# Reordering ScalarE, VectorE and GpSimd work in the attention loop of a fused attention, GRU and linear kernel

## What was changed

No instruction is added or removed; only their order on three engines changes.

GpSimd: at g = 2, i = 2 the inverse root `inverse_rms(3)` moves ahead of `add_tokens(4)`, and `block_sums(g + 6)` (g = 0 and 1) moves from i = 1 to i = 0. ScalarE: the copy to `oT` of the tile before moves ahead of both `round_y` at i = 0; `normalise_tokens(g + 2)` moves ahead of `projection_out(n - 1)` at i = 3; `select_blocks` moves from i = 0 to i = 3 of the group before. VectorE: at i = 0 of groups 1 to 6 the two transposes of the probabilities move ahead of the two `rest_of_y`.

```diff
@@ GpSimd
+                    if i == 2 and g == 2:
+                        inverse_rms(3)
                     if i == 2 and g + 2 < NG:
                         add_tokens(g + 2)
-                    if i == 2 and g == 2:
-                        inverse_rms(3)
...
-                    if i == 1 and g + EARLY < NG:
+                    if i == 0 and g + EARLY < NG:
                         block_sums(g + EARLY)
@@ ScalarE
+                if i == 3 and g + 3 < NG and g != 2:
+                    select_blocks(g + 3)
                 softmax_exp(n, n % 2, 0)
-                if i == 0 and 0 < g < NG - 2:
-                    select_blocks(g + 2)
                 if i == 2 and g + 2 < NG:
                     spread_out(g + 2, 0)
                 softmax_exp(n, n % 2, 1)
-                if i == 0 and 0 < g < NG - 1:
-                    round_y(g + 1, 0)
                 if i == 1 and not last_group:
                     k_chunk(g + 1, 1)
                 if n > 0:
                     attn_out(n - 1)
...
                 if i == 0 and 0 < g < NG - 1:
+                    round_y(g + 1, 0)
                     round_y(g + 1, 1)
...
                 if i == 3 and not last_group:
                     v_half(g + 1, 1)
+                if i == 3 and g + 2 < NG:
+                    normalise_tokens(g + 2)
+                if i == 3 and g == 2:
+                    select_blocks(g + 3)
                 if n - 1 in BY_POOL:
                     projection_out(n - 1)
...
-                if i == 3 and g + 2 < NG:
-                    normalise_tokens(g + 2)
@@ VectorE
                 if n + 1 < NT:
                     softmax_mask(n + 1, (n + 1) % 2)
+                if i == 0 and 0 < g < NG - 1:
+                    transpose_probs(n, n % 2)
                 if i == 0 and g + 1 < NG:
                     rest_of_y(g + 1)
...
-                if i == 0 or g == NG - 1:
+                if n == 0 or g == NG - 1:
                     transpose_probs(n, n % 2)
```

## The program it belongs to

```python
# 1. conditioning: 8 block sums per sequence, keys, softmax over blocks, projection, then a normalisation
keys = rms_norm(block_sums @ Wk.T) * rms_weight
attended = softmax(keys @ q) @ block_sums
y = layer_norm(x + attended @ Wo.T)          # per token, EPS 1e-6
# 2. causal attention with 32 heads of 8 features, and a residual
q, k, v = split(y @ W_attn + b_attn)
x = x + softmax(mask(q @ k.T / sqrt(8)) + alibi) @ v @ W_proj + b_proj
# 3. a GRU over the 32 tokens (h0 = cond), a linear layer, and a residual
h = gru(h0, x)
out = x + h @ (weight * scale_weight).T + bias
```

## Baseline

| | |
|---|---|
| time, median of 3 runs | 432.9 us (432.26 to 433.55) |
| the profiled execution's own time | 432.87 us |
| its span in the profile | 431.1 us |
| PE (TensorE matmul) busy | 402.6 us, 93% |
| DVE (VectorE) busy | 322.7 us, 75% |
| ACT (ScalarE) busy | 227.0 us, 53% |
| POOL (GpSimd) busy | 159.7 us, 37% |
| PE busy from 145 to 170 us | 24.37 of 25 us, granted clock 1.00 |
| longest chain of waits by engine | PE 72%, DVE 8%, ACT 8%, POOL 6%, issue 5% |

### Its profile

How to read it: one execution, slowest core, us unless ns; L and a number is a source line. 1 busy time by engine, 2 the same in 40 slices (tenths; PEclk the granted TensorE clock), 3 DMA queues, 4 the chain that set the end, 5 groups by cost and what they waited for, 6 DMA issues and landing times.

```text
span 431.1 us, 14973 instructions
## 1 busy us (share of the span) xinstructions
PE 402.6 (93%) x6216; PEld 338.8 (79%) x6216; DVE 322.7 (75%) x944; ACT 227.0 (53%) x563; POOL 159.7 (37%) x220
## 2 busy tenths in 40 slices
PE   8899879999889999999996798999999999999994
PEld 6557667777777878687785697999999999999984
DVE  3597887888898989888989465676767676767675
ACT  7254557666575666767654443444444444444331
POOL 7763395695765839475776300000000000000000
PEclk9999999999999999999999899999999999999999
DMA  7952422222222323222221000000000000000001
GB/s 284 395 212 83 121 68 79 83 71 82 94 77 83 96 81 94 78 77 76 64 65 54 3 0 2 0 27 26 24 26 25 26 25 26 27 24 26 25 26 73
DMA packets 33539, 30.46 MB, mean 71 GB/s; under 512 B 3392, under 2 KB 28608, under 8 KB 33472
## 3 DMA queue, kind: packets, MB, share of 16 engines
q1 hardware_dynamic: 33472, 29.51, 20.6%
HBM read 16.92 MB, written 8.39 MB: 59 GB/s over the span
## 4 chain that ended last, share of the span: by engine, by line
PE 72%; DVE 8%; ACT 8%; POOL 6%; issue 5%; DVEq 0%; POOLq 0%; ACTq 0%
PE ps_s L1506 7%; PE ps_t L1506 7%; PE ps_o L1506 7%; PE ps_m L1443 6%; PE ps_s L1579 5%; PE ps_s L1405 5%; PE ps_t L1579 5%; PE ps_a L1579 4%; PE ps_t L1331 4%; PE ps_t L1340 4%; PE ps_m L1579 4%; PE ps_a L1331 3%; PE ps_o L1423 3%; POOL sc L551 3%; ACT y L653 2%
## 5 line engine op out<-in xcount | busy, mean ns | idle before, releaser
L551 POOL TENSOR_TENSOR sc<-masked,mx 128x512 f32<-128x512 f32 x64 | 66.4, 1061 | 65.7 <-DVE mx L1027 65.7
L691 ACT ACTIVATE sc<-sc 128x512 f32<-128x512 f32 x64 | 39.6, 627 | 22.3 <-POOL sc L551 21.9
L1035 DVE STREAM_TRANSPOSE pT<-sc 128x512 f32<-128x512 f32 x64 | 43.0, 694 | 7.2 <-ACT sc L691 7.2
L1019 DVE COPY_PREDICATED masked<-kst,ps_s 128x512 f32<-128x512 int32 x64 | 44.0, 735 | 0.1
L1443 PE MATMUL ps_m<-oT,w_p 128*128 128x128 f32 x256 | 36.0, 285 | 7.6 <-ACT oT L611 7.6
L1443 PEld LDWEIGHTS ps_m<-oT,w_p 128*128 128x128 f32 x256 | 32.9, 195 | 12.6 <-ACT oT L611 11.2
L813 ACT ACTIVATE zg<-ps_t,brz 128x128 f32<-128x128 f32 x64 | 20.1, 365 | 39.6 <-PE ps_t L1506 37.3
L1027 DVE TENSOR_REDUCE mx<-masked 128x16 f32<-128x512 f32 x64 | 40.3, 670 | 0.2
L1405 PE MATMUL ps_s<-kbd,qn 32*32 32x128 f32 x2048 | 37.8, 272 | 1.3 <-issue 1.3
L1165 DVE SCALAR_TENSOR_TENSOR rg<-ps_o,vec,rg 128x128 f32<-128x128 f32 x64 | 19.5, 345 | 24.8 <-PE ps_o L1506 23.9
L1506 PEld LDWEIGHTS ps_s<-hT,w_hh 128*128 128x128 f32 x256 | 33.1, 191 | 5.0 <-DVE hT L1183 2.8
(11 more groups left out here) (170 smaller groups left out, 840.5 us busy)
## 6 DMA issues: line engine op xcount, KB each, us to landing
xf<-in_x_feat SPq DMA_DIRECT2D x8, 512.0 KB, 9.5
kbd<-kn SPq DMA_DIRECT2D x64, 64.0 KB, 2.0
v_dram<-vn SPq DMA_DIRECT2D x16, 256.0 KB, 2.8
vbd<-v_dram SPq DMA_DIRECT2D x64, 64.0 KB, 2.1
out_feat<-ost SPq DMA_DIRECT2D x16, 256.0 KB, 2.0
xg<-in_x_tok SPq DMA_DIRECT2D x24, 128.0 KB, 2.2
xg<-in_x_tok SPq DMA_DIRECT2D x2, 512.0 KB, 8.3
w_qkv<-in_wqkv SPq DMA_DIRECT2D x1, 768.0 KB, 9.8
```

What stands on the lines that cost most here:

```text
L551: nc.gpsimd.tensor_tensor(shifted, kept, m.unsqueeze(2).to_broadcast([P, NH // 2, S]), ALU.subtract).then_inc(sc_sub, 1)
L691: nc.scalar.activation(part, part, ACT.Exp).then_inc(sc_exp, 1)
L1019: nc.vector.copy_predicated(kept, keep.unsqueeze(1).to_broadcast([P, NH // 2, S]), ps_s[:, h * 512:(h + 1) * 512].rearrange("p (h k) -> p ...
L1035: nc.vector.transpose(pT[:, cols], sc[:, p, cols]).then_inc(pt_out, 1)
```

## A guess before measuring

The prediction took TensorE to bound the attention loop. Its terms, 1.4 + 0.2 + 1.0 = 2.6 us, less a little for stalls that return later, gave 430.7 us, with a range of 429.0 to 432.6.

## Measured

New time over old: 0.9953, so close to no change.

| | before | after |
|---|---|---|
| time, median of 5 runs | 433.09 us (432.26 to 433.68) | 430.56 us (429.6 to 432.75) |
| ratio of the times | | 0.9953, 95% interval 0.993 to 0.9975 |
| the profiled execution's own time | 432.87 us | 431.93 us |
| its span | 431.1 us | 430.1 us |
| PE busy | 402.6 us | 402.5 us |

The change makes the kernel faster by about 2.5 us, with five executions on each side. The profiled execution after is one of its slower ones and shows only 1 us of that. The two traces, one for each kernel, are read for where stalls came and went, and the medians for how much a part is worth.

A forecast was written before the change was run, and what follows sets the result against it.

The forecast's parts named there:

- the three terms: Attention loop: 1.4 us in groups 3 to 6, 0.2 us in groups 1 and 2, 1.0 us for the inverse root.
- TensorE bounds the loop, so only its stalls can be taken back.: Attention loop, 145 to 170 us: TensorE is busy 24.37 of 25 us, so only its few stalls can be won.
- Once the copy goes first the projection starts about 0.5 us earlier.: Groups 3 to 6, i = 0: four projection waits for oT, 2.2 us in sum; each projection starts about 0.5 us earlier.
- The transposes of the probabilities in VectorE's idle time give 0.1 to 0.2 us per group: At i = 0: VectorE's idle 1.04 us takes the transposes, probabilities are ready when the keys end, 0.1 to 0.2 us.
- Part is given back, and 0.35 us per group stays.: Groups 3 to 6: later rounding and remainder leave the keys some 0.2 us; 0.35 us in all for each group.
- 0.1 us each for groups 1 and 2.: Groups 1 and 2, which show no wait for the copy to oT: a gain of 0.1 us each.
- The wait for `cs` goes with the root first, 1.0 us.: At g = 2: the wait for cs, behind 2.6 us of token additions, should go with the root first, 1.0 us.
- The block sums give nothing.: GpSimd at i = 0: the block sums, 2.3 us, fit into 2.63 us of idle time and give nothing.
- The way to slower: Remainders of y queue behind transposes, keys stall about 0.4 us in six groups, 434.5 us; slower by over 0.3%: chance 0.08.

## Review

### Why the forecast time was met for the wrong reasons

The forecast was 430.7 us, 2.6 us faster in terms: 1.4 us in four groups and 0.2 us in two, mainly for ScalarE's copy to `oT` going first, 1.0 us for the inverse root going first, nothing from the block sums. The kernel took 430.56 us against 433.09 us before. The time was met by luck: none of the three terms is what brought it.

**The main cause of the measured gain is VectorE's reordering (the transposes of the probabilities ahead of the remainder of y), and in it the part in groups 5 and 6.** With that reordering alone the kernel took 429.65 us against 432.43 before; with it in groups 5 and 6 alone 430.02 against 433.13; with all of the change but it 432.54 against 432.43. What goes in those groups are three stalls of TensorE in the middle of the scores, at 183.88, 209.45 and 214.25 us of the kernel before. The profile books 0.53, 0.52 and 0.21 us of them as idle; from the start of one matmul to the start of the next they are 0.80, 0.79 and 0.48 us, 2.07 us in all, and TensorE leads by 2.1 us behind them. They are waits of TensorE for its own code, as far as the traces can tell: when 20 matmul records more were put at the start of the kernel, the two stalls of this kind that remained stood 20 records earlier in the program, behind the same count of records (4,128 in both, and 596 against 595), and all 22 such stalls of the eight traces stand at places that are whole multiples of about 126 records apart, 2.3 to 3.1 us behind the start of a 16 KB instruction packet.

The medians give 2.8 us (VectorE's reordering alone) and 3.1 us (in groups 5 and 6 alone), and the stalls 2.1 us of that. The rest goes with TensorE's granted clock, which fell to half for 3.4 us, mostly at the change from attention to GRU, in fewer executions: its mean was 0.997 or more, which leaves no room for such a fall, in 7 of 11 and 4 of 6 executions, and in 1 of 41 before. Among the executions below that the gain is 1.7 and 1.9 us. Why is not shown. In the whole change none of the five executions reached 0.997, so its 2.5 us do not come from this.

How the transposes act on the code is argued from the traces and not shown by a run. TensorE's sequencer stands at probabilities times values until the transposes are in, at 180.22 us before. The next instruction packet starts at 181.4, and TensorE resumes in the scores at 183.88, 2.5 us after that start. With the reordering in groups 5 and 6 alone the transposes are in at 177.9, the packet starts at 180.3, and the scores (182.75) run without a stall. The Trainium skill (Runtime: NRT & Kernel Launch, Instruction fetch mechanics) has the sequencer fetch code in 16 KiB blocks of 256 instructions on its own queue while it executes. The trace agrees with the block: 49 packets of 16 KB, and places about 126 matmul records apart, each with its weight load, 252 instructions. The Trainium skill, in the same section, calls the cost of crossing a block mostly hidden. That holds for most packets here, since the kernel before has four such stalls in the loop; where it does not hold, a single crossing cost 0.21 to 1.56 us of idle time in the eight traces.

Step by step:

- "TensorE bounds the loop, so only its stalls can be taken back." It held, but the list of stalls was cut short: I summed the waits that name an engine and left out the three "issue" waits in the scores, 1.3 us among the waits of TensorE, which are the ones that count.
- "Once the copy goes first the projection starts about 0.5 us earlier." It held in groups 3 to 5, where TensorE gained 0.49 to 0.60 us at the projection, and by half in group 6 (0.28 us), where a wait of 0.59 us for the copy stayed. The transposes of y lost their wait as forecast, 0.16 us in the profile, which was worth 0.16 to 0.56 us in groups 3, 4 and 6. In group 5 a stall of 0.78 us for code came there instead, and it came in all three kernels that have ScalarE's new order (0.78 to 1.18 us).
- "The transposes of the probabilities in VectorE's idle time give 0.1 to 0.2 us per group, since the probabilities are ready when the keys end." This named the part that brings the gain, for a reason that the trace does not support: in the kernel before, in group 4, the transposes end at 155.46 us and the keys at 155.65, and the probabilities start at 155.61 without a wait. The gain came at other places, in three stalls for code.
- "Part is given back, and 0.35 us per group stays." This step failed. I let the first remainder of y start as soon as its rounding was done, at 153.1, though VectorE is then within its transposes. The keys waited 0.46 to 0.56 us for it in five groups, and in group 4 it took 1.72 us from the projection to the keys instead of 0.92. Without VectorE's part the keys and the probabilities still lost 0.39 and 0.21 us. With ScalarE's order put back the kernel took 429.30 us, no slower than with it: the term is about zero.
- "0.1 us each for groups 1 and 2." It failed: at the keys and the probabilities ScalarE's part without VectorE's cost 0.59 and 0.60 us there, and there was no wait for the copy to take away. With VectorE's reordering alone these two groups came out even, a wait of the keys of 0.55 us against one for the division of 0.67 us.
- "The wait for `cs` goes with the root first, 1.0 us." It failed: the wait went from 1.04 to 0.71 us, and with GpSimd's order put back the kernel took 430.41 us, the same as the whole change. The product that follows the root took 1.14 us instead of 0.16 and ended with GpSimd's token addition.
- "The block sums give nothing." It held as far as GpSimd's whole part is worth nothing; they were not tried apart from the root.
- The way to slower named the keys' wait behind the transposes. The wait came as described (2.6 us in five groups); it was paid for by what the same reordering brings. The 434.5 us given for it is not the sum of its terms: 432.9 us and 0.4 us in each of six groups make 435.3 us before any gain.
- Two more stalls for code came with the whole change, 1.25 us at 150.78 us and 0.78 us at 176.78 us, which no term foresaw. They are in the one trace that was kept of it; whether its faster executions have them is not known.

### What to carry to other kernels

Count the "issue" stalls in the middle of a run of small matmuls as a suspect of their own: set two traces with the same instruction order against each other, instruction by instruction, and look where the lead changes. A stall that stays behind the same count of instructions when code is put ahead of it is a wait for code, and work that lets the engine's sequencer go on earlier may remove it, or bring one at another place. When an operation is moved ahead on one engine, work through the whole queue of the engine that its output goes to, and count what is pushed back there, before booking the gain.

### What the runs showed of the hardware

- A VectorE product of 128 x 3 elements with both inputs in SBUF took 0.16 us alone and 1.10 to 1.14 us while GpSimd ran an addition with both inputs in SBUF, ending within 0.02 us of it. The Trainium skill (SBUF — State Buffer, Who interferes with whom) states that a VectorE instruction with two SBUF inputs contends with a GpSimd instruction that reads SBUF, and that the shared port pair behind this is an exclusive lock; the trace agrees.
- Behind the start of an instruction packet TensorE resumed after 2.3 to 3.1 us, at the 22 places of the eight traces where it stalled in this way (181.4 to 183.88, 206.6 to 209.45, 211.8 to 214.25 us in the kernel before; 147.7 to 150.78 us after).
- The granted clock fell to half for about 3.4 us at the change from attention to GRU, at 240 to 245 us, in five of the eight profiled executions and stayed full in the other three (in the kernel before it is half at 241.5 to 244.9 us, so the clock is not full in the whole of the attention loop); ahead of it TensorE has waits of about 1.2 us in each tile of the last group, with and without the fall. The kernel before, and the one with VectorE's reordering in groups 5 and 6, 240 to 250 us (columns: stretch, us, busy us of PE, PEld, DVE, ACT, POOL with counts, clock, DMA share, GB/s):

```profile
240.00:250.00 10.00, 8.35 (x111) 7.38 (x112) 3.77 (x9) 4.90 (x13) 2.50 (x5) 0.83 0.01 2
```

```profile
240.00:250.00 10.00, 9.53 (x134) 8.91 (x133) 4.76 (x14) 5.12 (x14) 1.01 (x2) 1.00 0.01 2
```

The first has the clock at 1.2 GHz for part of the stretch (0.83 on average), the second at 2.4 GHz throughout. Between 215 and 262 us that is worth 1.6 us (a lead of 2.06 us that becomes 3.63), which is about half of the spread between runs of one kernel. What decides it was not tried; that it is rarer with VectorE's reordering is told above.
